# A transpose of the unit matrix ahead of every second batch of products

## The chip, the cores and the metric

The kernel runs on the eight cores of one Trainium2 chip. Each core works on an eighth of the matrices, and the cores exchange nothing. The time of a run is the device time of the slowest core, in microseconds. A chip is two dies of four cores each (cores 0 to 3 and 4 to 7).

## The reference

The input x holds 32 x 32 matrices of 128 x 128 in fp32. They are normalised in groups of two channels; each normalised matrix A is divided by its Frobenius norm and goes through five steps of a Newton-Schulz iteration for the matrix square root; the result, scaled back, is added to x.

```python
A2 = A.reshape(b_s * c, n_c, n_c)
normA = jnp.sqrt(jnp.sum(A2 * A2, axis=(1, 2)))
Y = A2 / normA[:, None, None]
Z = jnp.broadcast_to(I, A2.shape)
for _ in range(NUM_ITER):          # 5
    T = 0.5 * (3.0 * I - jnp.matmul(Z, Y))
    Y = jnp.matmul(Y, T)
    Z = jnp.matmul(T, Z)
sA = Y * jnp.sqrt(normA)[:, None, None]
...
x = x + _L0_conv_ref(_gn(x))       # the lines above, with A = _gn(x)
```

`_gn` takes mean and variance over two channels of an image, without weights.

## The kernel before

A core has 128 matrices. They are worked on in 8 steps of 16, and each step in 4 batches of 4 matrices. A batch of products fills one of the eight PSUM banks (4 x 128 columns of fp32). The iteration is rewritten as polynomials, so that a step consists of ten kinds of products of 128 x 128 matrices on TensorE: aa, pp1, y2t, w2, ww, pp2, v, y4, w4 and y5, each for four batches. A matrix product appears in the trace as two records, so that one kind of one step has 32 records.

Some products need the transpose of a matrix that another product has left. In the first steps TensorE makes these by transposes (at, pn, wt, p2n, by the helper `transposes`, line 1339). In the later steps VectorE transposes 32 x 32 squares within a batch (line 843), and SyncE moves the twelve squares off the diagonal to their places by DMA (line 344; twelve of them, or eight for pp2, per tile), while GpSimd makes those on the diagonal (line 425). The first batch of aa, pp1, ww and pp2 then waits for all of these squares.

The order on every engine is written out by hand. TensorE's order (from line 1439 on, after `keep_warm`, which transposes the unit matrix while the first loads arrive) is a fixed sequence; from step 2 on it is a loop: ww(i), pp1(i+1), y2t(i+1), the small product of the means, w2(i+1), two batches of aa(i+2), the small product of the squares (line 1335), the other two batches of aa(i+2), pp2(i), v(i), y4(i), w4(i), y5(i). `claim` gives each turn the next of the eight banks and waits for the eviction of what was there eight turns before. Each function of a kind (aa, pp1 and so on) claims the bank, waits for its operands, and then calls `products` (line 1344 is its matmul), whose last matmul counts up a semaphore. An eviction on VectorE or ScalarE waits for that.

SyncE's order is one queue for everything: loads (line 332), stores (line 340) and the moves of squares (line 344). From step 2 on, it is: four stores of step i-1, the eight moves of pp2(i), the load of step i+4, twelve moves each of w(i+1), p(i+2) and a(i+3). ScalarE makes the normalised a_n (line 524) and copies y2t, w2, v and y4 out of their banks (lines 541 to 559).

Of the kernel before, what the change touches and what calls it, by code (L numbers as in the profile page):

```python
# [88 lines left out]
def newton_schulz_kernel(nc, x, out):  # L89
# [9 lines left out]
    with ExitStack() as ctx:  # L99
        def sb(name, shape, dt=F32):  # L100
            return ctx.enter_context(nc.sbuf_tensor(name, shape, dt))

        def sem(name):
            return ctx.enter_context(nc.semaphore(name))
# [5 lines left out]
        a_n = [sb(f"a_n_{i}", matrices) for i in range(2)]  # L110
        a_t = [sb(f"a_t_{i}", by_squares) for i in range(2)]
        p_t = sb("p_t", matrices)
        p_n = sb("p_n", by_squares)
        zq_n = sb("zq_n", matrices)
        w_n = [sb(f"w_n_{i}", matrices) for i in range(2)]
        w_t = [sb(f"w_t_{i}", by_squares) for i in range(2)]
        y2_t = [sb(f"y2_t_{i}", matrices) for i in range(2)]
        p2_t = sb("p2_t", matrices)
        p2_n = sb("p2_n", by_squares)
        v_t = sb("v_t", matrices)  # L120
        y4_t = sb("y4_t", matrices)
# [3 lines left out]
        eye = sb("eye", [N, N])  # L125
# [42 lines left out]
        aa_ps, p1_ready = sem("aa_ps"), sem("p1_ready")  # L168
        pn_ps, pn_ready = sem("pn_ps"), sem("pn_ready")
        pp1_ps, z_ready = sem("pp1_ps"), sem("z_ready")  # L170
        y2t_ps, y2t_ready = sem("y2t_ps"), sem("y2t_ready")
        w2_ps, w_ready = sem("w2_ps"), sem("w_ready")
        wt_ps, wt_ready = sem("wt_ps"), sem("wt_ready")
        ww_ps, p2_ready = sem("ww_ps"), sem("p2_ready")
        p2n_ps, p2n_ready = sem("p2n_ps"), sem("p2n_ready")
        pp2_ps, q_ready = sem("pp2_ps"), sem("q_ready")
        v_ps, v_ready = sem("v_ps"), sem("v_ready")
        y4_ps, y4_ready = sem("y4_ps"), sem("y4_ready")
        w4_ps, t5_ready = sem("w4_ps"), sem("t5_ready")
        y5_ps, y5_ready = sem("y5_ps"), sem("y5_ready")  # L180
# [52 lines left out]
        def done(s, b):  # L233
            return s * BATCHES + b + 1
# [7 lines left out]
        def by_pe(what, s):  # L242
            return s in BY_PE[what]
# [7 lines left out]
        def squares_of(what, s, each):  # L251
            return (by_squares_before(what, s) + 1) * each
# [7 lines left out]
        def pe_transposes_of(what, s, b):  # L260
            return by_pe_before(what, s) * BATCHES + b + 1
# [37 lines left out]
        def mm(b):  # L299
            return range(b * BATCH_MATS, (b + 1) * BATCH_MATS)  # L300
# [22 lines left out]
        def t_of(tile, m):  # L323
            return tile[:, :, m, :]
# [995 lines left out]
        def _(pe):  # L1320
            def claim(kind, s, b=0):
                n = place[kind, s, b]
                if n >= BANKS:
                    pe.wait_ge(*evicted(*TURNS[n - BANKS]))
                return bank[n % BANKS]
# [13 lines left out]
                    ins = nc.tensor.transpose(into[:, i], src[:, m], eye[:])  # L1339
                ins.then_inc(signals, 1)  # L1340

            def products(into, b, lhs_t, rhs, signals):
                for i, m in enumerate(mm(b)):
                    ins = nc.tensor.matmul(into[:, i], lhs_t(m), rhs(m), start=True, stop=True)  # L1344
                ins.then_inc(signals, 1)
# [6 lines left out]
            def aa(s, b):  # L1352
                into = claim("aa", s, b)
                if by_pe("a", s):
                    pe.wait_ge(at_ready, pe_transposes_of("a", s, b))
                elif b == 0:
                    pe.wait_ge(a_copied, squares_of("a", s, len(DIAGONAL)))
                    pe.wait_ge(at_moved, squares_of("a", s, len(OFF_DIAGONAL) * MOVES))
                pe.wait_ge(a_p1_ready, done(s, b))
                products(into, b, lambda m: a_n[s % 2][:, m], lambda m: t_of(a_t[s % 2], m), aa_ps)  # L1360

            def pn(s, b):
                into = claim("pn", s, b)
# [3 lines left out]
            def pp1(s, b):  # L1367
                into = claim("pp1", s, b)
                if by_pe("p", s):
                    pe.wait_ge(pn_ready, pe_transposes_of("p", s, b))  # L1370
                elif b == 0:
                    pe.wait_ge(p_diagonal, squares_of("p", s, len(DIAGONAL)))
                    pe.wait_ge(pn_moved, squares_of("p", s, len(OFF_DIAGONAL) * MOVES))
                products(into, b, lambda m: p_t[:, m], lambda m: t_of(p_n, m), pp1_ps)

            def y2t(s, b):
                into = claim("y2t", s, b)
                pe.wait_ge(z_ready, done(s, b))
                products(into, b, lambda m: zq_n[:, m], lambda m: t_of(a_t[s % 2], m), y2t_ps)

            def w2(s, b):
                into = claim("w2", s, b)
                pe.wait_ge(y2t_ready, done(s, b))
                products(into, b, lambda m: y2_t[s % 2][:, m], lambda m: zq_n[:, m], w2_ps)

            def wt(s, b):
                into = claim("wt", s, b)
# [3 lines left out]
            def ww(s, b):  # L1391
                into = claim("ww", s, b)
                if by_pe("w", s):
                    pe.wait_ge(wt_ready, pe_transposes_of("w", s, b))
                elif b == 0:
                    pe.wait_ge(w_copied, squares_of("w", s, len(DIAGONAL)))
                    pe.wait_ge(wt_moved, squares_of("w", s, len(OFF_DIAGONAL) * MOVES))
                pe.wait_ge(w_p1_ready, done(s, b))
                products(into, b, lambda m: w_n[s % 2][:, m], lambda m: t_of(w_t[s % 2], m), ww_ps)

            def p2n(s, b):
                into = claim("p2n", s, b)
# [3 lines left out]
            def pp2(s, b):  # L1406
                into = claim("pp2", s, b)
                if by_pe("p2", s):
                    pe.wait_ge(p2n_ready, pe_transposes_of("p2", s, b))
                elif b == 0:  # L1410
                    pe.wait_ge(p2_diagonal, squares_of("p2", s, len(DIAGONAL)))
                    pe.wait_ge(p2_copied, squares_of("p2", s, len(BESIDE)))
                    pe.wait_ge(p2_moved, squares_of("p2", s, len(REST) * MOVES))
                products(into, b, lambda m: p2_t[:, m], lambda m: t_of(p2_n, m), pp2_ps)

            def v(s, b):
                into = claim("v", s, b)
                pe.wait_ge(q_ready, done(s, b))
                products(into, b, lambda m: zq_n[:, m], lambda m: t_of(w_t[s % 2], m), v_ps)

            def y4(s, b):
                into = claim("y4", s, b)
                pe.wait_ge(q_ready, done(s, b))
                products(into, b, lambda m: zq_n[:, m], lambda m: y2_t[s % 2][:, m], y4_ps)

            def w4(s, b):
                into = claim("w4", s, b)
                pe.wait_ge(v_ready, done(s, b))
                products(into, b, lambda m: v_t[:, m], lambda m: zq_n[:, m], w4_ps)

            def y5(s, b):
                into = claim("y5", s, b)
                pe.wait_ge(y4_ready, done(s, b))
                pe.wait_ge(t5_ready, done(s, b))
                products(into, b, lambda m: y4_t[:, m], lambda m: p2_t[:, m], y5_ps)

            def keep_warm(times):
                for _ in range(times):
# [15 lines left out]
            at(0, 0)  # L1454
            sq_product(2)
            aa(0, 0)
            at(0, 1)
            pn(0, 0)
            aa(0, 1)
            pp1(0, 0)  # L1460
            at(0, 2)
            pn(0, 1)
            y2t(0, 0)
            at(0, 3)
            aa(0, 2)
            mean_product(3)
            w2(0, 0)
            aa(0, 3)
            pp1(0, 1)
            wt(0, 0)  # L1470
            for b in range(2, 4):
                pn(0, b)
            y2t(0, 1)
            sq_product(3)
            pp1(0, 2)
            w2(0, 1)
            pp1(0, 3)
            y2t(0, 2)
            wt(0, 1)
            ww(0, 0)  # L1480
            w2(0, 2)
            mean_product(4)
            ww(0, 1)
            y2t(0, 3)
            wt(0, 2)
# [3 lines left out]
            for b in range(2):  # L1489
                pp2(0, b)  # L1490
            wt(0, 3)
            ww(0, 2)
            for b in range(2):
                y4(0, b)
            ww(0, 3)
            p2n(0, 2)
            v(0, 0)
            p2n(0, 3)
            pp2(0, 2)
            sq_product(4)  # L1500
            w4(0, 0)
            pp2(0, 3)
            y4(0, 2)
            v(0, 1)
            y4(0, 3)
            for b in range(3):
                aa(1, b)
# [6 lines left out]
            for b in range(2, 4):  # L1514
                v(0, b)
            y2t(1, 0)
            pn(1, 3)
            for b in range(1, 3):
                w4(0, b)
# [7 lines left out]
            for b in range(1, 3):  # L1527
                w2(1, b)
            w4(0, 3)
            aa(2, 0)  # L1530
            pp1(1, 3)
# [105 lines left out]
```

## Time and profile before

| | before |
|---|---|
| time, median of 2 runs | 340.63 us (340.3 and 340.97) |
| profiled execution | 339.74 us |
| its slowest core's span | 337.7 us (core 2) |
| spans of the eight cores | 332.6 to 337.7 us |
| TensorE busy | 321.3 us (95%), 2770 records |
| VectorE busy | 259.9 us (77%) |
| ScalarE busy | 205.8 us (61%) |
| GpSimd busy | 171.1 us (51%) |

The span goes from the first to the last instruction of one core; the profiled execution's own time is that of the slowest core with what lies around it. PE stands for TensorE, DVE for VectorE, ACT for ScalarE, POOL for GpSimd, SP for SyncE; a name with a q is the queue of an engine (SPq issues DMAs). Records of TensorE overlap: each is shown from the reading of its operands to its modelled end, so the pace is read from start to start. Tiles are shown without their numbers (`p_n` stands for p_n and p2_n, `y_t` for y2_t and y4_t, and so on). A bracket at a row's end gives the idle time of the engine before it and what ended it.

### The profile page before, as it was taken

What the parts mean: (1) busy time and instruction counts of PE and PEld (TensorE: products, weight loads), DVE (VectorE), ACT (ScalarE), POOL (GpSimd) and SP (SyncE); (2) the same over time, 40 slices, a digit from 0 to 9 for tenths busy, and PEclk for the clock granted to TensorE, in tenths of its full rate; (3) what the DMA queues carried; (4) which work ended last, traced back from release to release, by engine and by line L of the source; (5) the groups of instructions that cost most, each with busy time, mean ns of one, the idle gap of its engine ahead of it and who ended that gap; (6) DMA issues with size and microseconds to landing.
All of it is one profiled execution on the core that took longest, in us unless ns stands there. A gap on an engine that the chain in (4) does not pass through costs nothing.

```text
span 337.7 us, 9450 instructions; the slowest of 8 cores (332.6 to 337.7 us)
## 1 busy us (share of the span) xinstructions
PE 321.3 (95%) x2770; PEld 316.2 (94%) x2770; DVE 259.9 (77%) x644; ACT 205.8 (61%) x476; POOL 171.1 (51%) x142
## 2 busy tenths in 40 slices
PE   7699999999999999989999999979999999999994
PEld 6489999999889999989999999979999999999994
DVE  4989899989997988699779988768797438414726
ACT  1234795967746398838976497637967452875040
POOL 0123360512896358656786459636787535814100
PEclk9959999999999999999999999979999999999998
DMA  5880012030336643864376533843255424231304
GB/s 145 234 238 8 3 34 62 16 82 1 82 85 150 177 109 93 187 170 122 88 168 165 154 79 80 181 102 78 60 148 134 101 68 137 54 91 41 88 0 124
DMA packets 46704, 34.95 MB, mean 104 GB/s; under 512 B 5312, under 2 KB 38080, under 8 KB 46656
## 3 DMA queue, kind: packets, MB, share of 16 engines
q1 hardware_dynamic: 46656, 34.36, 40.4%
q8 instruction: 24, 0.39, 0.5%
q14 instruction: 24, 0.20, 0.2%
HBM read 8.39 MB, written 8.39 MB: 50 GB/s over the span
## 4 chain that ended last, share of the span: by engine, by line
PE 60%; SPq 18%; DVE 8%; issue 6%; DMA 4%; ACT 2%; DVEq 0%; POOL 0%; ACTq 0%; POOLq 0%
PE bank L1344 57%; SPq L344 15%; PE bank L1339 3%; DMA x_sb<-x 2%; ACT a_n L524 2%; SPq L340 2%; DMA out<-x_sb 1%; DMA p_n<-blocks_p 1%; DVE x_sb L935 1%; DVE p_n L913 1%; SPq L332 1%; DVE zq_n L923 1%; DVE p_t L906 1%; DVE blocks_a L843 1%; DVE a_bias L795 1%
## 5 line engine op out<-in xcount | busy, mean ns | idle before, releaser
L425 POOL TENSOR_TENSOR p_n<-blocks_p,eye_pd 32x512 f32<-32x512 f32 x44 | 55.7, 1267 | 37.9 <-DVE blocks_p L843 32.8
L1344 PE MATMUL bank<-p_n,p_t 128*128 128x128 f32 x512 | 64.1, 283 | 3.7 <-DMA p_n<-blocks_p 3.6
L412 POOL TENSOR_TENSOR a_n<-a_n,eye_p 128x512 f32<-128x512 f32 x32 | 40.3, 1274 | 52.3 <-DVE blocks_a L843 31.6
L1344 PEld LDWEIGHTS bank<-p_n,p_t 128*128 128x128 f32 x512 | 61.5, 198 | 4.6 <-issue 4.6
L412 POOL TENSOR_TENSOR w_n<-w_n,eye_p 128x512 f32<-128x512 f32 x32 | 40.0, 1275 | 33.8 <-PE bank L1339 20.9
L524 ACT ACTIVATE a_n<-x_sb,a_bias,a_scale 128x128 f32<-128x128 f32 x120 | 48.2, 488 | 9.3 <-DVE a_bias L795 9.1
L445 POOL TENSOR_TENSOR x_sb<-x_sb,y_t 128x512 f32<-128x512 f32 x28 | 34.8, 1275 | 17.4 <-ACT y_t L565 17.2
L553 ACT ACTIVATE v_t<-bank 128x512 f32<-128x512 f32 x32 | 19.1, 597 | 33.1 <-PE bank L1344 33.0
L928 DVE SCALAR_TENSOR_TENSOR p_t<-bank,eye 128x512 f32<-128x512 f32 x32 | 21.1, 684 | 23.5 <-PE bank L1344 23.5
L565 ACT ACTIVATE y_t<-bank,out_scale 128x128 f32<-128x128 f32 x112 | 29.6, 395 | 7.7 <-PE bank L1344 7.7
L1344 PE MATMUL bank<-a_t,a_n 128*128 128x128 f32 x256 | 32.9, 282 | 0.5 <-POOL a_n L412 0.5
L737 DVE BATCH_NORM_STATS2 stats<-x_sb 128x6 f32<-128x128 f32 x128 | 29.5, 272 | 3.6 <-DMA x_sb<-x 3.3
L541 ACT ACTIVATE y_t<-bank 128x512 f32<-128x512 f32 x32 | 18.7, 595 | 22.0 <-PE bank L1344 21.6
L843 DVE STREAM_TRANSPOSE blocks_p<-p_t 128x512 f32<-128x512 f32 x44 | 30.6, 695 | 1.5 <-DMA p_n<-blocks_p 1.5
L1344 PEld LDWEIGHTS bank<-a_t,a_n 128*128 128x128 f32 x256 | 30.8, 196 | 0.9 <-issue 0.9
L906 DVE TENSOR_TENSOR p_t<-bank,eye_pt 128x512 f32<-128x512 f32 x32 | 21.2, 678 | 13.4 <-PE bank L1344 13.3
L1344 PE MATMUL bank<-zq_n,y_t 128*128 128x128 f32 x256 | 31.3, 277 | 0.1
L1344 PE MATMUL bank<-a_t,zq_n 128*128 128x128 f32 x256 | 31.0, 276 | 0.0
L1344 PE MATMUL bank<-w_t,w_n 128*128 128x128 f32 x256 | 30.8, 275 | 0.0
L1344 PE MATMUL bank<-p_t,y_t 128*128 128x128 f32 x256 | 30.4, 276 | 0.1
L1344 PE MATMUL bank<-zq_n,v_t 128*128 128x128 f32 x256 | 30.3, 275 | 0.0
L1344 PE MATMUL bank<-w_t,zq_n 128*128 128x128 f32 x256 | 30.2, 275 | 0.0
(74 smaller groups left out, 581.3 us busy)
## 6 DMA issues: line engine op xcount, KB each, us to landing
x_sb<-x SPq DMA_DIRECT2D x32, 256.0 KB, 6.0
out<-x_sb SPq DMA_DIRECT2D x32, 256.0 KB, 3.2
p_n<-blocks_p SPq DMA_DIRECT2D x112, 64.0 KB, 2.0
a_t<-blocks_a SPq DMA_DIRECT2D x84, 64.0 KB, 2.0
w_t<-blocks_w SPq DMA_DIRECT2D x72, 64.0 KB, 2.4
```

Of the source, the lines that this page charges most:

```text
L344: sp.dma_start(dst[j * SQUARE:(j + 1) * SQUARE, i], blocks[i * SQUARE:(i + 1) * SQUARE, j]).then_inc(moved, MOVES)
L412: return nc.gpsimd.tensor_tensor(tile[:, bs(b)], tile[:, bs(b)], on_batch(eye_p1), ALU.add)
L425: return nc.gpsimd.tensor_tensor(dst[rows, i], blocks_p[rows, i], eyes, ALU.add)
L445: nc.gpsimd.tensor_tensor(x_sb[:, s % SLOTS, bs(b)], x_sb[:, s % SLOTS, bs(b)], y2_t[s % 2][:, bs(b)], ALU.add).then_inc(out_ready, 1)
L524: ins = nc.scalar.activation(a_n[s % 2][:, m], x_sb[:, s % SLOTS, m], ACT.Identity, scale=a_scale[:, s % 2, m:m + 1], bias=a_bias[:, s % 2 ...
L553: nc.scalar.activation(v_t[:, bs(b)], bank_of("v", s, b)[:], ACT.Copy).then_inc(v_ready, 1)
L565: ins = nc.scalar.activation(y2_t[s % 2][:, m], bank_of("y5", s, b)[:, i], ACT.Copy, scale=out_scale[:, s % SLOTS, m:m + 1])
L737: nc.vector.bn_stats(stats[:, s % 2, m], x_sb[:, s % SLOTS, m]).then_inc(chain_sem(chain_of(s, b), "stats_done"), 1)
L843: return nc.vector.transpose(batch_by_squares(blocks, b), of_banks(src[:, bs(b)]))
L906: nc.vector.tensor_tensor(p2_t[:, bs(b)], bank_of("ww", s, b)[:], on_batch(eye_pt), ALU.add).then_inc(p2_ready, 1)
L928: nc.vector.scalar_tensor_tensor(p2_t[:, bs(b)], bank_of("w4", s, b)[:], -0.5 / Q_SCALE ** 2, on_batch(eye_15), ALU.mult, ALU.add).then_in ...
L1344: ins = nc.tensor.matmul(into[:, i], lhs_t(m), rhs(m), start=True, stop=True)
```

## The change

`products` gets the step s as a further argument. From step 2 on, at batches 0 and 2, it first issues a transpose of the unit matrix `eye`, with `eye` as the identity, into the first 128 columns of the bank that the batch has claimed. The first product of the batch then overwrites these columns. Nothing reads the transpose, and it counts up no semaphore. All ten kinds call `products`; the small products of means and squares and the helper `transposes` are unchanged.

```diff
@@ -1339,7 +1339,10 @@
                     ins = nc.tensor.transpose(into[:, i], src[:, m], eye[:])
                 ins.then_inc(signals, 1)
 
-            def products(into, b, lhs_t, rhs, signals):
+            def products(into, b, lhs_t, rhs, signals, s):
+
+                if s >= 2 and b % 2 == 0:
+                    nc.tensor.transpose(into[:, 0], eye[:], eye[:])
                 for i, m in enumerate(mm(b)):
                     ins = nc.tensor.matmul(into[:, i], lhs_t(m), rhs(m), start=True, stop=True)
                 ins.then_inc(signals, 1)
@@ -1357,7 +1360,7 @@
                     pe.wait_ge(a_copied, squares_of("a", s, len(DIAGONAL)))
                     pe.wait_ge(at_moved, squares_of("a", s, len(OFF_DIAGONAL) * MOVES))
                 pe.wait_ge(a_p1_ready, done(s, b))
-                products(into, b, lambda m: a_n[s % 2][:, m], lambda m: t_of(a_t[s % 2], m), aa_ps)
+                products(into, b, lambda m: a_n[s % 2][:, m], lambda m: t_of(a_t[s % 2], m), aa_ps, s)
 
             def pn(s, b):
                 into = claim("pn", s, b)
@@ -1371,17 +1374,17 @@
                 elif b == 0:
                     pe.wait_ge(p_diagonal, squares_of("p", s, len(DIAGONAL)))
                     pe.wait_ge(pn_moved, squares_of("p", s, len(OFF_DIAGONAL) * MOVES))
-                products(into, b, lambda m: p_t[:, m], lambda m: t_of(p_n, m), pp1_ps)
...
```

The other calls (pp1, y2t, w2, ww, pp2, v, y4, w4, y5) get the argument `s` in the same way.

## Rows read from the trace of the kernel before

**Rows 1.** The page: busy time of each engine; TensorE's granted clock in 40 slices (tenths).

```profile
PE 321.3 (95%) x2770; PEld 316.2 (94%) x2770; DVE 259.9 (77%) x644; ACT 205.8 (61%) x476; POOL 171.1 (51%) x142
...
PEclk9959999999999999999999999979999999999998
```

**Rows 2.** The list of cores: span and mean granted clock of each.

```profile
core 2: 337.7 us, clock 0.981
core 3: 335.6 us, clock 0.983
...
core 6: 337.2 us, clock 0.998
```

**Rows 3.** Timeline of TensorE: start, length, line, operation, count, [idle before, releaser].

```profile
217.65 0.29 PE L1335 MATMUL bank<-sq_row,sum_w 128*128 128x16 f32 x2
217.79 2.03 PE L1344 MATMUL bank<-a_t,a_n 128*128 128x128 f32 x16
221.92 5.44 PE L1344 MATMUL bank<-p_n,p_t 128*128 128x128 f32 x32 [2.10 <-DMA p_n<-blocks_p]
227.20 3.74 PE L1344 MATMUL bank<-w_t,zq_n 128*128 128x128 f32 x32
230.77 3.74 PE L1344 MATMUL bank<-y_t,zq_n 128*128 128x128 f32 x32
```

**Rows 4.** Waits of TensorE on cores 2, 3, 6: sum, times, longest (us).

```profile
PE bank L1344 <- DMA p_n<-blocks_p: 3.6, 3, 2.1
...
PE bank L1344 <- DMA p_n<-blocks_p: 1.0, 2, 0.5
...
PE bank L1344 <- DMA p_n<-blocks_p: 2.6, 3, 1.8
```

**Rows 5.** Timeline of TensorE, core 2, the start of pp2 of step 2.

```profile
146.94 3.25 PE L1344 MATMUL bank<-p_n,p_t 128*128 128x128 f32 x27 [1.17 <-DMA p_n<-blocks_p]
```

**Rows 6.** Stretch 222 to 228, core 2, then core 6: engines' busy time, clock, DMA.

```profile
222.00:228.00 6.00, 6.00 (x40) 6.00 (x41) 4.60 (x8) 0.34 (x1) 0.14 (x1) 0.72 0.41 99
...
222.00:228.00 6.00, 5.29 (x47) 5.32 (x48) 5.26 (x9) 1.87 (x4) 1.28 (x2) 1.00 0.43 104
```

**Rows 7.** Chain of waits that ended last, core 2: start, length, what.

```profile
94.50 0.51 SPq L344
...
144.83 1.98 DMA p_n<-blocks_p
...
202.23 0.51 SPq L344
...
219.81 1.97 DMA p_n<-blocks_p
```

**Rows 8.** Timeline of TensorE, core 2, transposes between products.

```profile
59.38 1.04 PE L1339 MATMUL bank<-eye,p_t 128*128 128x128 f32 x8
60.26 0.29 PE L1330 MATMUL bank<-mean_sum,mean_w 128*128 128x8 f32 x2
...
62.27 0.60 PE L1339 MATMUL bank<-eye,p_t 128*128 128x128 f32 x4
62.70 1.95 PE L1344 MATMUL bank<-w_t,zq_n 128*128 128x128 f32 x16
```

**Rows 9.** Timeline of TensorE, core 2, transposes of the unit matrix at the start.

```profile
2.03 3.65 PE L1439 MATMUL bank<-eye 128*128 128x128 f32 x16 [2.03 <-POOL eye L407]
...
12.23 1.07 PE L1439 MATMUL bank<-eye 128*128 128x128 f32 x8
```

**Rows 10.** Timeline of ScalarE, core 2, copies and a_n of step 6.

```profile
195.61 1.05 ACT L559 ACTIVATE y_t<-bank 128x512 f32<-128x512 f32 x2
196.57 4.72 ACT L524 ACTIVATE a_n<-x_sb,a_bias,a_scale 128x128 f32<-128x128 f32 x12
```

**Rows 11.** Stretches near the start, core 2: length, TensorE busy, clock, DMA, GB/s.

```profile
18.00:24.00 6.00, 5.49 (x26) 0.50 0.92 249
24.00:60.00 36.00, 35.73 (x311) 0.99 0.13 32
```

More of the change, by code:

```diff
@@ L1373, in pp1 @@
                     pe.wait_ge(pn_moved, squares_of("p", s, len(OFF_DIAGONAL) * MOVES))
-                products(into, b, lambda m: p_t[:, m], lambda m: t_of(p_n, m), pp1_ps)
+                products(into, b, lambda m: p_t[:, m], lambda m: t_of(p_n, m), pp1_ps, s)
             def y2t(s, b):
@@ L1378, in y2t @@
                 pe.wait_ge(z_ready, done(s, b))
-                products(into, b, lambda m: zq_n[:, m], lambda m: t_of(a_t[s % 2], m), y2t_ps)
+                products(into, b, lambda m: zq_n[:, m], lambda m: t_of(a_t[s % 2], m), y2t_ps, s)
             def w2(s, b):
@@ L1383, in w2 @@
                 pe.wait_ge(y2t_ready, done(s, b))
-                products(into, b, lambda m: y2_t[s % 2][:, m], lambda m: zq_n[:, m], w2_ps)
+                products(into, b, lambda m: y2_t[s % 2][:, m], lambda m: zq_n[:, m], w2_ps, s)
             def wt(s, b):
@@ L1398, in ww @@
                 pe.wait_ge(w_p1_ready, done(s, b))
-                products(into, b, lambda m: w_n[s % 2][:, m], lambda m: t_of(w_t[s % 2], m), ww_ps)
+                products(into, b, lambda m: w_n[s % 2][:, m], lambda m: t_of(w_t[s % 2], m), ww_ps, s)
             def p2n(s, b):
@@ L1413, in pp2 @@
                     pe.wait_ge(p2_moved, squares_of("p2", s, len(REST) * MOVES))
-                products(into, b, lambda m: p2_t[:, m], lambda m: t_of(p2_n, m), pp2_ps)
+                products(into, b, lambda m: p2_t[:, m], lambda m: t_of(p2_n, m), pp2_ps, s)
             def v(s, b):
@@ L1418, in v @@
                 pe.wait_ge(q_ready, done(s, b))
-                products(into, b, lambda m: zq_n[:, m], lambda m: t_of(w_t[s % 2], m), v_ps)
+                products(into, b, lambda m: zq_n[:, m], lambda m: t_of(w_t[s % 2], m), v_ps, s)
             def y4(s, b):
@@ L1423, in y4 @@
                 pe.wait_ge(q_ready, done(s, b))
-                products(into, b, lambda m: zq_n[:, m], lambda m: y2_t[s % 2][:, m], y4_ps)
+                products(into, b, lambda m: zq_n[:, m], lambda m: y2_t[s % 2][:, m], y4_ps, s)
             def w4(s, b):
@@ L1428, in w4 @@
                 pe.wait_ge(v_ready, done(s, b))
-                products(into, b, lambda m: v_t[:, m], lambda m: zq_n[:, m], w4_ps)
+                products(into, b, lambda m: v_t[:, m], lambda m: zq_n[:, m], w4_ps, s)
             def y5(s, b):
@@ L1434, in y5 @@
                 pe.wait_ge(t5_ready, done(s, b))
-                products(into, b, lambda m: y4_t[:, m], lambda m: p2_t[:, m], y5_ps)
+                products(into, b, lambda m: y4_t[:, m], lambda m: p2_t[:, m], y5_ps, s)
             def keep_warm(times):
```

## The prediction

> **What bounds the kernel now.** I read the page's busy shares and slices first. TensorE is busy 95% of the span, and its granted clock is at the full level (2.4 GHz) in all slices but the third, the 27th and the last, where the products are done [rows 1]. A busy TensorE may be waiting inside, so I read the list of cores next: the eight end between 332.6 and 337.7 us, the time is the slowest one's, and core 6 is only half a microsecond behind core 2 [rows 2]. Then the timeline of TensorE: in the steady part one kind of product (16 matrices of a step, 32 records, as each product shows as two) follows the next without a gap. From 227.20 to 230.77 is 3.57 us for 32 records, so the pace is 0.1117 us a record, though each record is shown longer, since records overlap [rows 3]. So any record added in the steady part pushes everything behind it, unless TensorE would have stood waiting anyway.
>
> Where it waits is the next question. On core 2 the waits for the squares that SyncE moves sum to 3.6 us in three places [rows 4]. Two of them are pp2 of step 2 at 146.94, after 1.17 us [rows 5], and pp2 of step 4 at 221.92, after 2.10 us [rows 3]; the third, the 0.36 us left over, is pp1 of step 2 near 94, ahead of nearly all of the change. The second costs twice: the clock is at half level for a while behind it (mean 0.72 over six microseconds), and pp2 takes 5.44 us instead of 3.74. On core 6, with a 1.77 us wait in the same place, it stays at 1.00 [rows 6]. The chain of waits shows what ends these two: from 94.50 on it runs on SyncE's queue up to a landing that begins at 144.83, and again from 202.23 to the one at 219.81 [rows 7].
>
> **The change, part by part.** It only adds: one transpose of the unit matrix (one record) ahead of batches 0 and 2 of every kind, in steps 2 to 7. There are ten kinds that call products (aa, pp1, y2t, w2, ww, pp2, v, y4, w4, y5), so 10 x 6 x 2 = 120 records on each core. None is issued elsewhere, no DMA is moved, no semaphore is counted up by them. They write the first quarter of a bank that the batch has already claimed, and the first product overwrites it.
>
> *Price of one.* The trace has such records: 8 transposes from 59.38 to 60.26 (0.88 us) and 4 from 62.27 to 62.70 (0.43 us), between products at the full clock: 1.31 / 12 = 0.109 us each, boundaries included [rows 8]. That is the nearest row, with the same engine, shape and type, and I take it. From below: the two records of a squares' sum with only 16 columns hold the next product up from 217.65 to 217.79, or 0.07 us each [rows 3], though they stream an eighth of the columns; the sixteen records behind them take 2.03 us where sixteen others take 1.95 [rows 3, 8], so even this row leans to 0.11. From above: at the half level the first 16 unit transposes take 3.65 us, 0.23 each [rows 9]; since the steps concerned run at half clock only behind the 2.10 us wait, that end isn't taken. The record's own shown length is 0.60 - 3 x 0.109 = 0.27 us [rows 8], and that isn't the price: the next one starts after 0.109.
>
> The Trainium skill (TensorE: Matmul & The Clock Gate, Part 4: PE-mode transpose) gives about 275 ns for a transpose inside a kernel; the trace agrees with it as the length of a record and disagrees as a spacing. An estimate by that page as a spacing would be 120 x 0.275 = 33 us and some 373 us, and the measured spacing decides.
>
> *Sum on the path.* 120 x 0.109 = 13.1 us. The transposes stand behind the batch's waits in program order, so they cannot run in the wait of their own batch; they can only make later waits shorter. Every eviction of these batches is later by the same amounts; VectorE and ScalarE have slack, and no other instruction is queued behind a new wait, as there is none.
>
> *What the waits give back.* pp2 of step 2: between 94 and 146.94 TensorE gets 4 kinds of steps 2 and 3 and 5 of the next pass, 9 x 2 x 0.109 = 1.96 us, while SyncE's queue runs through without needing TensorE [rows 7]. The 1.17 us go. pp2 of step 4: between the end of pp2 of step 3 and here are nine kinds (v, y4, w4, y5, ww, pp1, y2t, w2, aa), again 1.96 us later. The chain to SyncE passes ScalarE, which makes a_n behind the copies of y4 [rows 10], so what v and y4 gain in length (four records, 0.44 us) shifts it too. The wait shrinks by about 1.5 us, to 0.6. A wait that short should not bring the half clock, since core 6 kept the full one behind 1.77 us [rows 6]; that gives 5.44 - 3.74 = 1.7 us back on core 2.
>
> *Per core, from its span.* Core 2: 337.7 + 13.1 - 1.2 - 1.5 - 1.7 = 346.4. Core 6, with 2.6 us of such waits, 1.8 the longest [rows 4], and no half clock: all but 0.3 go, 337.2 + 13.1 - 2.3 = 348.0. Core 3, with 1.0 us [rows 4]: 335.6 + 13.1 - 1.0 = 347.7. So the slowest core is another one than before, at 348.0. The profiled execution took 339.74 us with a span of 337.7, 2.0 outside it: 350.0. That execution lies 0.9 under the median of the two runs shown (340.63, from 340.3 to 340.97); half of this is put on for the spread between executions: **350.5 us**, 2.9% over 340.63.
>
> **Rivals.** First, *the waits stay* because SyncE's moves turn out to hang on TensorE's products more than the chain shows, so each is as late as TensorE itself. For it: the queue does wait for TensorE's steps by semaphore. Against: the chain's 50 us on SyncE alone [rows 7]. It gives 337.7 + 13.1 + 2.0 = 352.8, up to 353.7 with the 0.9.
>
> Second, *not slower*: the record hides partly beside its neighbours, because the unit matrix is both operands and no eviction waits for it. Its place is the front of each batch and its price is decisive: below (13.1 - 3.1) / 120 = 0.083 us a record the total stays within 2%, as 350.5 is 3.1 over the 347.4 where 2% lies. With the lower bound, 0.07: 120 x 0.07 = 8.4, so 350.5 - 4.7 = 345.8. Against it are the twelve transposes between products, none under 0.1 us in the mean [rows 8]; for it, that in those rows the operands change from one record to the next and evictions follow.
>
> Third, *the clock*. If transposes kept TensorE from its full clock, each step might get a half-clock stretch like the one on core 2, at 1.7 us each: six of them are 10 us, and 360 us. Against: the unit transposes at the start went from 0.23 us each to 1.07 / 8 = 0.13 with hardly anything but transposes before [rows 9], and from 24 to 60 us, with dozens of transposes among the products, the mean is 0.99; the half level of 18 to 24 lies ahead of all that the change touches [rows 11]. The Trainium skill (the same page, Part 4) states this rule, that a transpose doesn't count as activity for the full clock; by it 360 us, and the trace speaks against. The opposite, a gain by steadier activity, has at most core 2's 1.7 us to win and is in the sum.
>
> Fourth, *the change does nothing*: the added instructions, whose result nobody reads, don't reach the engine. Nothing in the diff removes them: some 340 us.
>
> **How the numbers follow.** Forecast 0.78, with a range of its own of 348.5 to 352; waits stay 0.09; hidden records 0.09; clock 0.02; nothing happens 0.02. The range of 347 to 353.5 holds the forecast and most of the first rival, and leaves out most of the second, the third and the fourth. A measurement of this kernel can tell about 2% from no change, so "slower" begins at 347.4. Slower: forecast, first and third rival, less a little for a forecast that ends too low: 0.87. Within 2%: 0.11. Faster by 2% would need 6.8 us of gain, and all waits with the half clock are 3.6 + 1.7 = 5.3 ahead of any price: 0.02.
>
> **What would show it.** In the profile after: 120 more records on TensorE; the start of one kind to the start of the next in the steady part 3.57 + 2 x 0.109 = 3.79 us; pp2 of step 2 without a wait and pp2 of step 4 with under 1 us and a clock of 1.00 behind it; the rest of the waits, before 94 us, as before. The prediction is wrong if a kind takes under 3.74 us (hidden records), if the two waits are still over 1 us (first rival), or if the granted clock falls in steps that showed 1.00.

## The result and the profile after

The changed kernel takes 348.21 us (median of 11 runs) against 340.03 us for the kernel before, run beside it (10 runs): ratio 1.0232, 95% interval 1.0209 to 1.0256, so slower by 8.2 us by these medians (7.9 by the ratio). The forecast was 350.5 us, 9.9 over the median then shown; the measured time lies 2.3 us under it, within 347 to 353.5. Ratios here and below leave out executions in which one die of the chip ran disturbed, so a ratio can differ a little from the quotient of two medians.

The page of the changed kernel (core 0, the slowest one now; columns as in [rows 1], then the shares of the chain of waits, then one group with count, busy time, mean length and idle time ahead of it):

```profile
PE 333.7 (96%) x2890; PEld 329.2 (95%) x2890; DVE 258.6 (75%) x644; ACT 206.2 (60%) x476; POOL 171.2 (49%) x142
...
PEclk9999999999999999999999999999999999999999
...
PE 89%; DVE 5%; issue 3%; DMA 1%; POOL 0%; DVEq 0%; SPq 0%; ACT 0%; POOLq 0%; ACTq 0%
...
L1345 PE MATMUL bank<-eye 128*128 128x128 f32 x120 | 33.0, 275 | 0.1
```

The 120 added records are there, the page shows no slice at the half level (for the start see the paragraph on the clock below), and the chain is 89% TensorE, with 0% on SyncE's queue, along which it ran for most of 50 us before [rows 7]. The group's 33.0 us and 275 ns are shown lengths, which overlap with their neighbours; the cost has to be read from starts. The timeline of TensorE on core 0 (start, length, line, operation, count), around a small product, at the start of pp2 of step 4, and in the steady part:

```profile
178.70 0.29 PE L1330 MATMUL bank<-mean_sum,mean_w 128*128 128x8 f32 x2
178.85 0.31 PE L1345 MATMUL bank<-eye 128*128 128x128 f32 x1
178.99 1.95 PE L1347 MATMUL bank<-zq_n,y_t 128*128 128x128 f32 x16
...
224.91 0.27 PE L1345 MATMUL bank<-eye 128*128 128x128 f32 x1
225.02 1.95 PE L1347 MATMUL bank<-p_n,p_t 128*128 128x128 f32 x16
...
228.70 0.27 PE L1345 MATMUL bank<-eye 128*128 128x128 f32 x1
228.81 1.95 PE L1347 MATMUL bank<-w_t,zq_n 128*128 128x128 f32 x16
230.60 0.27 PE L1345 MATMUL bank<-eye 128*128 128x128 f32 x1
230.71 1.95 PE L1347 MATMUL bank<-w_t,zq_n 128*128 128x128 f32 x16
232.49 0.27 PE L1345 MATMUL bank<-eye 128*128 128x128 f32 x1
```

From a transpose to the first product behind it is 0.11 us, and one kind takes 232.49 - 228.70 = 3.79 us where it took 3.57 [rows 3], which is two records at 0.11. At 224.91, where before TensorE had waited 2.10 us and then run at the half clock [rows 3, 6], there is no bracket: no wait. Behind a small product the transpose holds the next one up for 0.14 us, but the sixteen records after it take 1.95 us, where directly behind a small product they took 2.03 [rows 3]; of 0.11 us only about 0.06 is lost at these eight places, 0.4 us in all.

The list of cores, to be read beside [rows 2]:

```profile
core 0: 346.2 us, clock 0.999
...
core 2: 344.8 us, clock 0.992
core 3: 343.8 us, clock 0.998
...
core 6: 345.9 us, clock 0.975
```

Core 2 lost 7.1 us, core 6 lost 8.7. My reading is that the added records cost every core the same, and that each core gets back what it had waited. To take the start-up out, I measure from the start of pp1 of step 2 to the end of the last product, which holds 118 of the 120. Before, on core 2: from 94.30 (the start behind the 0.36 us wait there) to 333.05, 238.75 us. After, on core 0, from the first to the last of these rows:

```profile
95.32 0.30 PE L1345 MATMUL bank<-eye 128*128 128x128 f32 x1
...
338.93 1.95 PE L1347 MATMUL bank<-p_t,y_t 128*128 128x128 f32 x16
```

That is 338.93 + 1.95 - 95.32 = 245.56 us, 6.8 more, while 118 x 0.109 is 12.9. So 6.1 us were given back on this way between two cores.

All eight cores can be set side by side in the same way. They take 235.2 to 238.8 us before and 245.3 to 245.8 after. Adding up how much later than the pace (0.1117 us a record, 0.109 a transpose) records start, I get 3.4 to 7.1 us of standing still or half clock before and 0.6 to 1.1 after. What is left without that is 231.8 us on every core before and 244.7 on every core after. The difference is the 12.9 us of 118 full prices, on each core, and core 2 before less core 0 after is 7.0 - 0.9 = 6.1 us. The experiments ask by run times whether this holds: whether waits went, or a record costs less than 0.109.

### The profile page after: what moved, and what is told of

It reads as the page before. It is cut to its first block, busy times and chain, and to the rows that moved or that the text cites. A ratio compares the mean times of both kernels' runs of the same rounds, so it can differ in the third digit from the quotient of the medians.

```text
span 346.2 us, 9690 instructions; the slowest of 8 cores (343.8 to 346.2 us)
## 1 busy us (share of the span) xinstructions
PE 333.7 (96%) x2890; PEld 329.2 (95%) x2890; DVE 258.6 (75%) x644; ACT 206.2 (60%) x476; POOL 171.2 (49%) x142
## 4 chain that ended last, share of the span: by engine, by line
PE 89%; DVE 5%; issue 3%; DMA 1%; POOL 0%; DVEq 0%; SPq 0%; ACT 0%; POOLq 0%; ACTq 0%
PE bank L1347 80%; PE bank L1345 4%; PE bank L1339 3%; DMA x_sb<-x 1%; DVE x_sb L935 1%; PE bank L1442 1%; DVE p_t L906 1%; DVE stats L737 1%; DVE p_n L913 1%; PE bank L1330 1%; POOL a_n L412 0%; DVE root_half L786 0%; PE bank L1335 0%; DVE zq_n L923 0%; DVE a_n L838 0%
## 5 line engine op out<-in xcount | busy, mean ns | idle before, releaser
L1347 PE MATMUL bank<-p_n,p_t 128*128 128x128 f32 x512 | 62.7, 276 | 0.0
L1347 PEld LDWEIGHTS bank<-p_n,p_t 128*128 128x128 f32 x512 | 60.1, 192 | 0.4 <-issue 0.2
L445 POOL TENSOR_TENSOR x_sb<-x_sb,y_t 128x512 f32<-128x512 f32 x28 | 34.8, 1278 | 19.6 <-ACT y_t L565 19.4
L906 DVE TENSOR_TENSOR p_t<-bank,eye_pt 128x512 f32<-128x512 f32 x32 | 21.5, 681 | 17.0 <-PE bank L1347 16.9
L1345 PE MATMUL bank<-eye 128*128 128x128 f32 x120 | 33.0, 275 | 0.1
L1347 PE MATMUL bank<-a_t,zq_n 128*128 128x128 f32 x256 | 31.7, 276 | 0.4 <-DVE zq_n L899 0.4
L1347 PE MATMUL bank<-zq_n,v_t 128*128 128x128 f32 x256 | 31.0, 275 | 0.0
L1347 PE MATMUL bank<-w_t,zq_n 128*128 128x128 f32 x256 | 30.9, 275 | 0.0
```

The lines of the kernel that those rows point to most:

```text
L445: nc.gpsimd.tensor_tensor(x_sb[:, s % SLOTS, bs(b)], x_sb[:, s % SLOTS, bs(b)], y2_t[s % 2][:, bs(b)], ALU.add).then_inc(out_ready, 1)
L906: nc.vector.tensor_tensor(p2_t[:, bs(b)], bank_of("ww", s, b)[:], on_batch(eye_pt), ALU.add).then_inc(p2_ready, 1)
L1345: nc.tensor.transpose(into[:, 0], eye[:], eye[:])
```

## The experiments

Theory A: a record always costs TensorE its 0.109 us, and the rest is time in which TensorE had stood still. Theory B: the record is partly hidden beside its neighbours, and each costs 8.2 / 120 = 0.068 us.

### Half of the transposes, early or late

```diff
-                if s >= 2 and b % 2 == 0:
+                if s >= 2 and b % 2 == 0 and place[kind, s, b] < place["pp2", 4, 0]:     # early; late: >=
```

> Only the 60 transposes whose place in TensorE's order lies ahead of pp2 of step 4 are kept (those up to aa of step 6). Theory A: a record always costs TensorE its 0.109 us, and what the change cost less than 120 x 0.109 = 13.1 us was taken out of waits and short stalls that end with pp2 of step 4; so these 60 cost 6.55 us less about 4.5 us of such waits: some 2 us over before, ratio about 1.006, with no wait left at pp2 of steps 2 and 4. Theory B: part of each record is hidden beside its neighbours, so half of the records cost half of the 8.2 us measured: 4.1 us, ratio 1.012.

> Only the other 60 transposes are kept, from pp2 of step 4 on, where the trace of before shows hardly any wait. Theory A: nearly the full price, 60 x 0.109 = 6.55 us less at most 0.5 us of short stalls at pp2 of steps 5 and 6: 6.1 us over before, ratio 1.018, and the waits at pp2 of steps 2 and 4 stay as in before. Theory B: half of the 8.2 us, ratio 1.012.

Early: ratio 1.0059 (1.0037 to 1.0082), 2.0 us over before. Late: 1.016 (1.013 to 1.019), 5.4 us. The same sixty records cost nearly three times as much behind the waits as ahead of them; equal shares (1.012) lie outside both intervals. The waits on the squares of pp2 in the timelines of the slowest core (early, core 1, first two rows; late, core 3, last two) show the change of place:

```profile
262.70 3.81 PE L1347 MATMUL bank<-p_n,p_t 128*128 128x128 f32 x32 [1.10 <-DMA p_n<-blocks_p]
296.03 3.81 PE L1347 MATMUL bank<-p_n,p_t 128*128 128x128 f32 x32 [0.93 <-DMA p_n<-blocks_p]
```

```profile
147.90 3.81 PE L1347 MATMUL bank<-p_n,p_t 128*128 128x128 f32 x32 [1.56 <-DMA p_n<-blocks_p]
...
222.06 0.30 PE L1345 MATMUL bank<-eye 128*128 128x128 f32 x1 [0.94 <-DMA p_n<-blocks_p]
```

With the late half alone the waits at pp2 of steps 2 and 4 stay, as forecast. With the early half alone they are gone from the slowest core (core 2 keeps one of 0.62 us at step 2), but two that neither kernel has on its slowest core appear at pp2 of steps 5 and 6. That wasn't forecast, so the 2 us came out with waits in it that the forecast did not have: TensorE, without transposes there, arrives before the squares. Part of what the early half saves is given back there, and the whole change hides it again.

### Two transposes in each place

```diff
                     nc.tensor.transpose(into[:, 0], eye[:], eye[:])
+                    nc.tensor.transpose(into[:, 1], eye[:], eye[:])
```

> Two transposes in each of the places, 240 records. Theory A: with one in each place the waits are already gone, so the second 120 cost all of 120 x 0.109 = 13.1 us: 348.2 + 13.1 = 361.3 us, ratio 1.0625 to before. Theory B: the second costs what the first did, 8.2 us: 356.4, ratio 1.048. A clock that falls with more transposes (third rival of the prediction) would show as stretches at half level and over 365 us.

360.98 us, ratio 1.0611 (1.0592 to 1.0629). The second 120 cost 12.8 us, 0.106 each by the medians; theory B's 1.048 is far outside. From pp1 of step 2 to the last product every core now takes 258.1 us, with no bracket. The granted clock of the slowest core (7):

```profile
PEclk9559999999999999999999999999999999999999
```

Only the second and third slices, 9 to 27 us, are at the half level, ahead of the first added record at 77 us; from 30 us to the last product all eight cores show 1.00. So the third rival of the prediction falls too. Where there is nothing left to wait for, a record has its full price.

### The moves of pp2 ahead of the stores

```diff
+                move_p2(i)
                 for b in every:
                     store(i - 1, b)
-                move_p2(i)
```

> The kernel before, without any added transpose; in SyncE's order the moves of pp2 of step i stand ahead of the four stores of step i-1 (four issues of about 0.6 us). Theory A: the waits at pp2 of steps 2 and 4 end with SyncE's queue, so moves that come some 2.5 us earlier remove them, and the half clock behind the longest one: about 3 us less than before, 337 us, ratio 0.991. Rival: the wait at pp2 follows from VectorE's and GpSimd's squares, or the queue gives the time back later (the loads and the moves of w come as late as before): no change, ratio 1.00.

343.17 us, ratio 1.0085 (1.0064 to 1.0105): slower, so my forecast was wrong, and by more than the rival's no change. The waits at pp2 of steps 2 and 4 did go, but others came at pp1. The timeline of the slowest core (6), pp1 of steps 3 and 4:

```profile
134.24 3.81 PE L1344 MATMUL bank<-p_n,p_t 128*128 128x128 f32 x32 [1.27 <-DMA p_n<-blocks_p]
...
173.38 3.81 PE L1344 MATMUL bank<-p_n,p_t 128*128 128x128 f32 x32 [1.64 <-DMA p_n<-blocks_p]
```

The waits of SyncE's own queue tell why (core 1 in both, before first, then this run; sum, times, longest in us):

```profile
SPq L335 <- DMA out<-x_sb: 3.6, 1, 3.6
```

```profile
SPq L335 <- DMA out<-x_sb: 12.0, 3, 4.4
```

A load waits until the stores out of the same slot have landed. Before, the eight moves of pp2 stood between the stores and the load and covered the landing; now the queue stands still for some 4 us in each of the two passes of the loop that load, and the moves of w and p behind it are late. The wait had moved with the queue, which speaks for SyncE as what ends it, and shows that the queue has no slack there.

### A shorter queue, without and with the transposes

```diff
-        REST = [square for square in OFF_DIAGONAL if square not in BESIDE]
+        REST = [(i, (i + 3) % SQUARES) for i in range(SQUARES)]
+        SOME = BESIDE + REST          # 8 of 12, for p and w
...
-            move_squares(blocks_p, p_n, pn_moved, OFF_DIAGONAL)
+            move_squares(blocks_p, p_n, pn_moved, SOME)
```

The moves of w and all counts that wait for p and w are changed in the same way.

> The kernel before, with fewer moves on SyncE: of the twelve squares off the diagonal only eight are moved for p and w, and four instead of eight for pp2 (the others keep what is there, so a part of the transposes is left out). That is twelve issues of about 0.6 us less per step on SyncE's queue; TensorE's work is the same. Theory A: the waits at pp2 of steps 2 and 4 end with SyncE's queue, and no other wait takes their place when the queue is shorter: 3 to 4 us less than before, 336 to 337 us, ratio 0.99. Rival: the squares of VectorE and GpSimd end the waits, or they reappear at another product as in the run with the moves of pp2 first: 340 us or more.

> The same shorter queue, with the 120 transposes of the change. Theory A: without waits that they could shorten they cost all of 120 x 0.109 less about 0.4 us behind the small products: 12.7 us over the run with the shorter queue alone, so 348 to 349 us, the same as the change itself (348.2). Theory B (the transposes are partly hidden beside their neighbours): 8.2 us over it, 344 to 345 us.

Without the transposes 336.46 us, ratio 0.9897 (0.9877 to 0.9917); with them 347.94, ratio 1.0232 (1.0205 to 1.0259). So the waits were worth 3.5 us of the slowest core, and with the transposes the shorter queue is worth nothing: the kernel is as slow as the change itself. The transposes cost 11.5 us here, between A's 12.7 and B's 8.2. The missing 1.2 us can be found in the traces. The timelines, first without (core 3), then with (core 4); each has the first row of pp1 of step 2, then w4 and y5 of step 3 (with the transposes, the second half of w4 and the first of y5, behind its transpose), and the last row:

```profile
95.61 3.62 PE L1345 MATMUL bank<-p_n,p_t 128*128 128x128 f32 x31
...
194.48 3.74 PE L1345 MATMUL bank<-zq_n,v_t 128*128 128x128 f32 x32
198.25 3.81 PE L1345 MATMUL bank<-p_t,y_t 128*128 128x128 f32 x32
...
325.88 3.74 PE L1345 MATMUL bank<-p_t,y_t 128*128 128x128 f32 x32
```

```profile
96.14 0.27 PE L1346 MATMUL bank<-eye 128*128 128x128 f32 x1
...
200.86 1.95 PE L1348 MATMUL bank<-zq_n,v_t 128*128 128x128 f32 x16
202.76 1.95 PE L1348 MATMUL bank<-p_t,y_t 128*128 128x128 f32 x16
...
339.50 1.95 PE L1348 MATMUL bank<-p_t,y_t 128*128 128x128 f32 x16
```

From first start to last end is 325.88 + 3.74 - 95.61 = 234.01 us without and 339.50 + 1.95 - 96.14 = 245.31 with: 11.3 for 118 records. (All eight cores agree: 234.0 to 234.1 without, 245.3 to 245.6 with.) But without them a kind takes 198.25 - 194.48 = 3.77 us, 0.20 over the 3.57 of a kind that isn't held up, and **no bracket** shows it: most of it lies within the shown length of the last record (194.48 + 3.74 = 198.22), and the 0.03 us behind that have no bracket either; the shortest bracket that I met on TensorE in the steady part reads 0.15. With them, sixteen records and a transpose take 202.76 - 200.86 = 1.90 = 1.79 + 0.11, no stall. Adding up all starts that lie later than the pace allows, the kernel with the shorter queue still has 2.2 us of such stalls from pp1 of step 2 on, 0.65 of them behind the eight small products; with the transposes 0.6 us are left, 0.3 of them there. The difference, 1.6 us, is 12.9 - 11.3. So A holds: also here the record costs 0.109, and short stalls give back the rest.

### The stores on another queue

```diff
@@ SyncE
-                for b in every:
-                    store(i - 1, b)
                 move_p2(i)
@@ ScalarE, behind the copies of the diagonal of a
+                for b in every:
+                    act.wait_ge(out_ready, done(i - 1, b))
+                    act.dma_start(out_dram[i - 1, :, bs(b)], x_sb[:, (i - 1) % SLOTS, bs(b)]).then_inc(out_stored[(i - 1) % SLOTS], 16)
```

> The kernel before, without any added transpose; the four stores of step i-1 are issued by ScalarE behind the copies of the diagonal of a (where it waits about 2 us for TensorE) and no longer by SyncE, so the moves of pp2 come some 2.5 us earlier and the loads still find the stores landed. Theory A: the waits at pp2 of steps 2 and 4 go and none comes back elsewhere: about 3 us less than before, 337 us, ratio 0.99. Rival: the issues make ScalarE late for the copies of y2t and w2, and TensorE waits there: 340 us or more.

337.59 us, ratio 0.9927 (0.9903 to 0.9952): it beats both kernels, by 2.5 us against before and some 10 against the change. The two longest waits left on its slowest core (5), at pp1 of step 3 and pp2 of step 4:

```profile
132.24 3.81 PE L1345 MATMUL bank<-p_n,p_t 128*128 128x128 f32 x32 [0.43 <-DMA p_n<-blocks_p]
221.59 3.81 PE L1345 MATMUL bank<-p_n,p_t 128*128 128x128 f32 x32 [0.65 <-DMA p_n<-blocks_p]
```

The time came out as forecast, the waits only in part: the wait at pp2 of step 4 is shorter but not gone, and there is one at pp1, where the forecast had none. So the queue's room is the lever, not TensorE's activity: part of the time that the change filled with 120 useless records can be had without them.

### Eight columns in place of 128

```diff
-                    nc.tensor.transpose(into[:, 0], eye[:], eye[:])
+                    nc.tensor.matmul(into[:, 0, 0:8], eye[:], eye[:, 0:8], start=True, stop=True)
```

> In place of each of the 120 transposes a product of the unit matrix with 8 of its columns (two records each, as all products). Theory A (a record holds TensorE for about 0.11 us whatever its columns): the trace of before shows 0.14 us to the next start behind such a product and 0.08 us on the first record after it, 0.22 in all: 120 x 0.22 = 26.6 us less the 5 us that the waits give back, 361 to 362 us. Theory B (columns set the price, as 8 of them stream in a sixteenth of the time): 0.14 us or less each, 352 us or less.

361.57 us, ratio 1.0637 (1.061 to 1.0664), as theory A had it. The timeline (core 3):

```profile
232.24 0.29 PE L1345 MATMUL bank<-eye 128*128 128x8 f32 x2
232.39 2.03 PE L1347 MATMUL bank<-p_n,p_t 128*128 128x128 f32 x16
234.25 0.29 PE L1345 MATMUL bank<-eye 128*128 128x8 f32 x2
```

From 232.24 to 234.25 is 2.01 us: 1.79 for the sixteen records and 0.22 for two that stream eight columns, 0.11 each, the price of a full record. The visible 0.15 to the next start is only part of it; the rest is in the 2.03. What both kinds of record share is a full set of 128 weights to load. The Trainium skill (TensorE: Matmul & The Clock Gate, section LDWEIGHTS) has the load of weights take their columns divided by 1.2, in ns; an estimate by that page is 128 / 1.2 = 107 ns. The trace agrees with its 0.11 us from start to start; the loads' own records are shown longer (149 ns for the transposes, 192 ns here), as they overlap too. No run here changed the number of weights, so that the load sets the price is argued and not shown.

## Why the prediction was right or wrong

**The price of one** (0.109 us, from twelve transposes between products) was right: 0.11 from start to start, 3.79 us a kind as forecast, 0.106 in the second 120. The lower bound, 0.07, was misread from the small products: the run with eight columns shows 0.11 for these too. The second rival, which rested on it, falls by the halves, the double dose and the pair with the shorter queue. The 275 ns of the Trainium skill (TensorE: Matmul & The Clock Gate, Part 4), given there beside a bf16 figure, is for these fp32 transposes again the shown length, 275 on the page of the profile, and not the spacing.

**The sum** of 13.1 us was too high by 0.4, since a transpose right behind a small product fills part of a stall that was there.

**What the waits give back** is the term that was mis-sized. For core 2 I had 2.7 us and 1.7 for the clock; its span rose by 7.1, so with 13.1 on the path 6.0 came back and not 4.4; for core 6 4.4 and not 2.3 (spans, with their different start-ups). Counted from the pace, core 2 had 7.0 us to give: 1.4 at pp2 of step 2, 2.3 at pp2 of step 4, 1.6 in the half clock behind it, and 1.6 in short stalls, 0.65 of these behind the small products. The number was near because this miss is small beside the 12.7 us of the price, which was right. The runs show three reasons. First, I read the waits from brackets, and these begin at the modelled end of a record; counted from the pace, the wait of 2.10 us [rows 3] is 221.92 - (217.79 + 16 x 0.1117 + 0.08) = 2.26. Second, a stall's first 0.16 us are hidden in the shown length of the record before it, and a few hundredths beyond that have no bracket either. Before, on core 2, one of them is 291.76 - 287.96 = 3.80 where 3.57 were due, at pp2 of step 6:

```profile
287.96 3.74 PE L1344 MATMUL bank<-zq_n,y_t 128*128 128x128 f32 x32
291.76 3.81 PE L1344 MATMUL bank<-p_n,p_t 128*128 128x128 f32 x32
```

Third, I kept 0.6 us of pp2's wait at step 4 on core 2 and 0.3 on core 6, because the transposes ahead of v and y4 would shift ScalarE's a_n by 0.44; after, no core waits there. SyncE's queue on core 2, before and then after, from the moves of a to those of pp2:

```profile
202.23 8.93 SPq L344 DMA_DIRECT2D a_t<-blocks_a  x12
...
213.89 6.52 SPq L344 DMA_DIRECT2D p_n<-blocks_p  x8
```

```profile
203.90 7.47 SPq L344 DMA_DIRECT2D a_t<-blocks_a  x12
...
214.19 5.76 SPq L344 DMA_DIRECT2D p_n<-blocks_p  x8
```

The queue was not held up but quicker: on core 2 its moves of a began 18.5 us behind the first product of pp2 of step 3 instead of 19.0, and the last of pp2's squares landed 17.4 us after that instead of 19.6. On all eight cores this second stretch took 18.0 to 19.6 us before and 16.9 to 17.8 after. The halves agree: 17.1 to 18.3 us with the transposes ahead of it, 18.2 to 19.6 without. So behind added transposes the queue was also faster, which the sum did not have; why the same moves took less time, no run shows.

**The slowest core** changed, as forecast, but to core 0 at 346.2 and not core 6 at 348.0. Once the waits are gone all cores have the same work on TensorE, and what lies around it decides which is last: pp1 of step 2 starts at 93.2 to 96.1 us, and 4.5 to 5.4 us follow the last product. In other runs of the changed kernel the slowest is core 2, 4, 6 or 7, so that a core came out as named or not would have been luck.

**The clock** came out as forecast: no half level behind pp2 of step 4, and none from 30 us to the last product on any core. The lower mean of core 6, 0.975 against 0.998, comes from the start. There the means of the list mislead: on core 0 after and core 6 before, the granted clock reads 1.00 while records start 0.213 us apart in places, as late as 21 us. In the steady part the spacing bears the clock out. The rule of the Trainium skill (TensorE: Matmul & The Clock Gate, Part 4) that transposes do not count as activity made no mark there: even 240 of them among the products brought no stretch at the half level. That a short wait brings no half clock was argued from one core; in the run with the late half, waits of 2.06 and 2.15 us at pp2 of step 4 (cores 0 and 5) brought none either, where the 2.10 us of core 2 before did, so the length of the wait alone does not tell.

**The first rival**, waits that stay, was wrong for the change. In the run with the early half, and with pp2's moves first, waits did appear at new places when the balance of TensorE and SyncE's queue was shifted; in the second the rows show the stores' landing behind it, and whether the rival's mechanism, moves as late as TensorE itself, is at work in the first was not traced.

## What to carry to other kernels

An instruction added to the engine that sets the pace costs its start-to-start time, less whatever that engine would have stood still behind it; so cost it place by place, with the stalls that lie downstream of each. Read those stalls from the starts and the known pace and not from idle brackets alone, as overlapping records hide the first part of each. Where filler on the bound engine seems cheap, ask what it is waiting for: here 2.5 us could be won by taking four issues a step off a full DMA queue.

## What the runs showed that I had not expected

A product of 8 columns costs TensorE as much as one of 128 (two records, 0.22 us). And an issue order that helps one product can cost more than it gives: the eight moves behind the stores had been covering the landing that the next load needs, 12.0 us of waiting against 3.6 on core 1.
